# Experts in fp32: single products on rows and weights as they are loaded, with weight buffers four deep

## The chip, the core and the metric

The kernel runs on one core of a Trainium2 chip. TensorE multiplies, ScalarE, VectorE and GpSimd do the rest, SyncE issues transfers; each engine works through its own queue and waits on semaphores. The metric is the device time of one execution in microseconds (us).

## The reference

The input is x, 8 x 256 x 512 (2048 tokens of D = 512), and a condition of 8 x 512. All is fp32. Layer 0 is attention and a quantised feed-forward layer; layer 1 is a GRU over the tokens and then a mixture of experts. Only the last is changed:

```
topk_idx, topk_w = _route(x, router_weight, e_bias)     # 8 of 64 experts for each token
buf = zeros((E, CAP, H)).at[flat_e, p].add(x[rows] * valid)   # E = 64, CAP = 256 rows per expert
g = einsum('ech,ehi->eci', buf, w_gate)                 # H = 512, I = 176
u = einsum('ech,ehi->eci', buf, w_up)
y = einsum('eci,eih->ech', silu(g) * u, w_down)
out = zeros((n, H)).at[rows].add(y[flat_e, p] * topk_w) + silu(x @ sh_gate) * (x @ sh_up) @ sh_down
```

In this problem the kernel sees the 2048 tokens as rows; every expert has 256 slots, 128 slots in each of two halves.

## The kernel before

The program has four stages, one after the other: layer 0, the GRU, the router with the shared MLP, and the experts. The first two are not touched.

**Router** (`router`). It loads, among others, the gate/up and down weights of experts 0 and 1 ahead of time (`ahead`, `load_gate_up`, `load_down`). For each of 16 tiles of 128 tokens it turns the hidden rows into token-major form (`turn_rows`, L1280): eight 128x128 bf16 transposes, four of the high halves of the values and four of the low ones, into one PSUM bank, which ScalarE copies out (L1370). So a row lies in the DRAM tensor `hs_rows` as 512 bf16 high halves and 512 bf16 low halves, with 64 routing weights behind them.

**Experts** (`experts`). 64 experts, one after the other, written as periods of an expert each; the middle ones lie in a hardware loop of four. What one expert e passes through:

1. GpSimd gathers its 256 rows by index from `hs_rows` (L1608), two transfers into `xg`, three experts ahead.
2. TensorE transposes them (`turn_x`, L1644): 8 bf16 transposes for each half. ScalarE copies the first half out of PSUM (L1710), VectorE the second (L1779), into `xgT`.
3. SyncE loads the weights into `wgu` and `wdn`, two buffers of each. ScalarE casts them to bf16 high parts (L1699, L1706), VectorE subtracts to get the low parts (L1768, L1774).
4. TensorE multiplies gate and up (`gate_up`, L1660): 3 column groups x 4 chunks of the 512 x the 3 products hi*hi, hi*lo, lo*hi, so 36 bf16 products of 256 columns.
5. ScalarE's sigmoid (L1716), VectorE's SiLU and product with up (L1784, L1792, L1793), and the split of the result into two bf16 halves (L1723, L1798).
6. TensorE multiplies down (`down`, L1675): 2 halves x 2 row groups (112 and 64) x 3, so 12 bf16 products of 512 columns.
7. ScalarE weighs the result by the routing weight (L1731) into `y`, and GpSimd scatter-adds it to `out_rows` (L1619). It does not issue the scatters of an expert before both of the last expert's have landed.

On TensorE one period is gate_up(e), turn_x(e+1), down(e-1). There is one `xgT`, so gate_up(e+1) needs both copies of step 2. All waits are written by hand with semaphores; each engine's order is that of its `period` function.

Of the kernel before, what the change touches and what calls it, by code (L numbers as in the profile page):

```python
# [31 lines left out]
RING = 4  # L32
CUT = (slice(0, IA), slice(IA, I))
# [32 lines left out]
class Kernel:  # L66
# [988 lines left out]
    def ahead(self, ctx):  # L1055

        nc = self.nc
        self.wgu = [ctx.enter_context(nc.sbuf_tensor(f"wgu{s}", [P, KC, 2 * I], F32)) for s in range(2)]
        self.wdn = [ctx.enter_context(nc.sbuf_tensor(f"wdn{s}", [IA, 2, D], F32)) for s in range(2)]
        self.slot_tok = ctx.enter_context(nc.sbuf_tensor("slot_tok", [P, NU], I32))  # L1060
        self.gu_ld = [ctx.enter_context(nc.semaphore(f"e_gu_ld{s}")) for s in range(2)]
        self.dn_ld = [ctx.enter_context(nc.semaphore(f"e_dn_ld{s}")) for s in range(2)]
# [15 lines left out]
    def router(self, ctx):  # L1078
# [80 lines left out]
        RW, DN = bank[5][:].bitcast(BF16), bank[6:8]  # L1159
# [14 lines left out]
        with nc.Block() as block:  # L1174
            @block.sync
            def _(sp):
# [5 lines left out]
                for s in range(2):  # L1182
                    self.load_gate_up(sp, s, s)
                    self.load_down(sp, s, s)
# [53 lines left out]
            def _(pe):  # L1238
# [93 lines left out]
            def _(act):  # L1332
# [17 lines left out]
                for c in range(NC):  # L1350
# [14 lines left out]
                    for t in range(CT):  # L1365
# [4 lines left out]
                        nc.scalar.copy(rows[t][:].bitcast(BF16), RW).then_inc(row_ready, 1)  # L1370
# [145 lines left out]
    def experts(self, ctx):  # L1516

        nc, io, ident, bank = self.nc, self.io, self.ident, self.bank
# [8 lines left out]
        identb = sb("identb_e", [P, P], BF16)  # L1527
        xg = [[sb(f"xg{r}_{h}", [P, D + E]) for h in range(2)] for r in range(RING)]
        wgu_part = [[sb(f"wgu_{n}{s}", [P, KC, 2 * I], BF16) for n in ("hi", "lo")] for s in range(2)]
        wdn_part = [[sb(f"wdn_{n}{s}", [IA, 2, D], BF16) for n in ("hi", "lo")] for s in range(2)]  # L1530
# [3 lines left out]
        ah = sb("ah", [IA, 2, CAP])  # L1534
        ahT = [[sb(f"ahT_{n}{s}", [IA, 2, CAP], BF16) for n in ("hi", "lo")] for s in range(2)]
        y = [[sb(f"y{s}_{h}", [P, D]) for h in range(2)] for s in range(2)]

        id_ready = sem("id_ready")
# [3 lines left out]
        blanked = sem("blanked")  # L1542
        gu_hi, gu_split, dn_hi, dn_split = sem("gu_hi"), sem("gu_split"), sem("dn_hi"), sem("dn_split")
        xT_done, xT_act, xT_dve, gu_done = sem("xT_done"), sem("xT_act"), sem("xT_dve"), sem("gu_done")
        sig_ready, gs_ready, ah_ready, a_hi, a_ready = (
            sem("sig_ready"), sem("gs_ready"), sem("ah_ready"), sem("a_hi"), sem("a_ready"))
        y_done, y_ready, act_turn = sem("y_done"), sem("y_ready"), sem("act_turn")

        XT = [bank[h][:].bitcast(BF16) for h in range(2)]
        GH, GT = bank[2:4], bank[4:6]  # L1550
        DN = bank[6:8]


        PARTS = ((0, 0), (0, 1), (1, 0))
# [26 lines left out]
        with nc.Block() as block:  # L1581
            @block.sync
            def _(sp):
                for s in range(2):
                    sp.wait_ge(gu_split, s + 1)
                    self.load_gate_up(sp, 2 + s, s)

                def refill(n, s, more):
                    sp.wait_ge(dn_split, n + 1)
                    self.load_down(sp, n + 2, s)  # L1590
                    if more:
                        sp.wait_ge(gu_split, n + 3)
                        self.load_gate_up(sp, n + 4, s)

                with sp.Fori(0, E // 2 - 2) as m:
                    for s in range(2):
                        refill(m * 2 + s, s, True)
                for s in range(2):
                    refill(E - 4 + s, s, False)
# [33 lines left out]
            def _(pe):  # L1633
                pe.wait_ge(id_ready, 1)

                def turn_x(t, ahead):
                    r = (t.r + ahead) % RING
                    for h in range(2):
                        pe.wait_ge(gathered[r][h], t.rounds(RING, ahead) * 16 + 16)
                        parts = xg[r][h][:, 0:D].bitcast(BF16)  # L1640
                        for part in range(2):
                            for k in range(KC):
                                at = (part * KC + k) * P
                                last = nc.tensor.transpose(XT[h][:, at:at + P], parts[:, part * D + k:(part + 1) * D:KC],  # L1644
                                                           identb[:])
                        last.then_inc(xT_done, 1)

                def gate_up(t):
                    e, s = t.number(), t.r % 2
                    pe.wait_ge(gu_split, e + 1)  # L1650
# [4 lines left out]
                    for out, cols in ((GH[s][0:IA, 0:CAP], slice(0, IA)),  # L1655
                                      (GH[s][:, CAP:2 * CAP], slice(IA, IA + P)),
                                      (GT[s][0:IA, 0:CAP], slice(IA + P, 2 * I))):
                        for k in range(KC):
                            for i, j in PARTS:
                                last = nc.tensor.matmul(out, wgu_part[s][j][:, k, cols], xgT[:, i, k, :],  # L1660
                                                        start=(k == 0 and (i, j) == PARTS[0]),
                                                        stop=(k == KC - 1 and (i, j) == PARTS[-1]))
                    last.then_inc(gu_done, 1)

                def down(t, ahead):
                    e, s = t.number(ahead), (t.r + ahead) % 2
                    pe.wait_ge(a_ready, e + 1)
                    pe.wait_ge(dn_split, e + 1)
                    for h in range(2):
                        if t.within(ahead - 1):  # L1670
                            pe.wait_ge(y_ready, e * 2 + h - 1)
                        for c in range(2):
                            rows = CUT[c].stop - CUT[c].start
                            for i, j in PARTS:
                                last = nc.tensor.matmul(DN[h][:], ahT[s][i][0:rows, c, h * P:(h + 1) * P],  # L1675
                                                        wdn_part[s][j][0:rows, c, :],
                                                        start=(c == 0 and (i, j) == PARTS[0]),
                                                        stop=(c == 1 and (i, j) == PARTS[-1]))
# [14 lines left out]
            def _(act):  # L1693
                def split_gu(t, ahead):
                    s = (t.r + ahead) % 2
                    act.wait_ge(gu_ld[s], t.rounds(2, ahead) * 16 + 16)
                    if t.within(ahead - 2):
                        act.wait_ge(gu_done, t.number(ahead - 2) + 1)
                    nc.scalar.copy(wgu_part[s][0][:], wgu[s][:]).then_inc(gu_hi, 1)  # L1699

                def split_dn(t, ahead):
                    s = (t.r + ahead) % 2
                    act.wait_ge(dn_ld[s], t.rounds(2, ahead) * 32 + 32)
                    if t.within(ahead - 2):
                        act.wait_ge(y_done, t.number(ahead - 2) * 2 + 2)
                    nc.scalar.copy(wdn_part[s][0][:], wdn[s][:]).then_inc(dn_hi, 1)  # L1706

                def keep_x(t, ahead):
                    act.wait_ge(xT_done, t.number(ahead) * 2 + 1)
                    nc.scalar.copy(xgT[:, :, :, 0:P], XT[0].rearrange("p (a k q) -> p a k q", a=2, k=KC)).then_inc(xT_act, 1)  # L1710
# [7 lines left out]

# [163 lines left out]
```

## Time and profile before

| | us |
|---|---|
| runs | 2333.06, 2339.52, 2351.09 (median 2339.52) |
| profiled execution | 2336.33 |
| its span, first to last instruction | 2334.4 |
| expert stage in it, from the first gate/up product to the end | 1719.4 to 2334.4 |
| mean granted TensorE clock | 0.926 |

The profile tells for each instruction when it started, how long it took and what its engine had waited for. Busy shares say how full an engine is, not what bounds the kernel; that is read from the waits and from the distance between equal instructions of two experts. A TensorE record lasts longer than the distance to the next one, as products are pipelined, so costs are read from starts. TensorE's weight loads (PEld) run beside its products.

### The profile page before, as it was taken

What the parts mean: (1) busy time and instruction counts of PE and PEld (TensorE: products, weight loads), DVE (VectorE), ACT (ScalarE), POOL (GpSimd) and SP (SyncE); (2) the same over time, 40 slices, a digit from 0 to 9 for tenths busy, and PEclk for the clock granted to TensorE, in tenths of its full rate; (3) what the DMA queues carried; (4) which work ended last, traced back from release to release, by engine and by line L of the source; (5) the groups of instructions that cost most, each with busy time, mean ns of one, the idle gap of its engine ahead of it and who ended that gap; (6) DMA issues with size and microseconds to landing.
All of it is one profiled execution on the core that took longest, in us unless ns stands there. A gap on an engine that the chain in (4) does not pass through costs nothing. (4 is left out here: it accounts for less than half of the span.)

```text
span 2334.4 us, 99860 instructions
## 1 busy us (share of the span) xinstructions
PE 2068.6 (89%) x42482; PEld 1372.7 (59%) x42501; DVE 1342.0 (57%) x3280; ACT 821.5 (35%) x1691; POOL 767.9 (33%) x995
## 2 busy tenths in 40 slices
PE   3998888988759999999999999979879898889986
PEld 2544444444327777777777777745456566556654
DVE  3345556555546666666666666674535656566563
ACT  1222323213212222222222222233245556666553
POOL 0000000000032333333333333322146766776674
PEclk9799999999869999999999999976579999999997
DMA  6000000001021111111111111131159999999996
GB/s 242 33 1 0 0 0 0 0 0 38 17 27 21 20 25 21 25 23 23 23 22 24 22 24 21 25 111 52 49 162 224 243 221 243 238 234 243 228 238 125
DMA packets 95972, 191.95 MB, mean 82 GB/s; under 512 B 14320, under 2 KB 41352, under 8 KB 95928
## 3 DMA queue, kind: packets, MB, share of 16 engines
q1 hardware_dynamic: 64856, 116.64, 19.8%
q0 software_dynamic: 28672, 71.32, 14.6%
q10 hardware_dynamic: 2400, 3.42, 0.4%
q8 instruction: 26, 0.43, 0.1%
q14 instruction: 18, 0.15, 0.0%
HBM read 127.39 MB, written 43.58 MB: 73 GB/s over the span
## 5 line engine op out<-in xcount | busy, mean ns | idle before, releaser
L848 PE MATMUL bank<-whi,hx 128*8 128x128 bf16 (+1 forms) x20480 | 483.4, 222 | 12.3 <-issue 8.2
L848 PEld LDWEIGHTS bank<-whi,hx 128*8 128x8 bf16 (+1 forms) x20480 | 361.0, 114 | 116.7 <-DVE hx L986 113.7
L848 PE MATMUL bank<-wlo,hx 128*8 128x128 bf16 (+1 forms) x12288 | 308.9, 219 | 0.6 <-issue 0.6
L1619 POOL DMA_INDIRECT out_rows<-y,slot_tok x128 | 236.4, 1847 | 166.9 <-DMA out_rows<-y,slot_tok 77.9
L1660 PE MATMUL bank<-xgT,wgu_hi 128*112 128x256 bf16 (+1 forms) x1536 | 275.1, 281 | 2.2 <-DVE xgT L1779 2.2
L827 PE MATMUL bank<-w_in,xc 128*128 (+1 forms) x528 | 231.7, 522 | 6.2 <-ACT gq L906 6.2
L999 POOL COPY xT<-hx 128x32 f32 x256 | 61.9, 242 | 531.1 <-DVE hx L986 531.1
L848 PEld LDWEIGHTS bank<-wlo,hx 128*8 128x8 bf16 (+1 forms) x12288 | 214.0, 95 | 0.7 <-issue 0.7
L1660 PE MATMUL bank<-xgT,wgu_lo 128*112 128x256 bf16 (+1 forms) x768 | 214.2, 279 | 0.0
L919 ACT ACTIVATE dr<-rT 128x32 f32<-128x32 f32 x256 | 67.8, 265 | 398.1 <-DVE rT L971 398.1
L971 DVE STREAM_TRANSPOSE rT<-bank 128x128 f32<-128x128 f32 x256 | 81.2, 317 | 219.3 <-PE bank L848 219.3
L1660 PEld LDWEIGHTS bank<-xgT,wgu_hi 128*112 128x112 bf16 (+1 forms) x1536 | 178.8, 122 | 37.9 <-issue 30.5
L1608 POOL DMA_INDIRECT xg<-hs_rows,slot_tok x128 | 173.4, 1355 | 48.4 <-issue 32.3
L1768 DVE TENSOR_TENSOR wgu_lo<-wgu,wgu_hi 128x1408 bf16<-128x1408 f32 x64 | 104.1, 1627 | 97.4 <-ACT wgu_hi L1699 97.2
L1644 PE MATMUL bank<-identb_e,xg 128*128 128x128 bf16 x1024 | 79.5, 223 | 65.8 <-DMA xg<-hs_rows,slot_tok 65.7
L1731 ACT ACTIVATE y<-bank,xg 128x512 f32<-128x512 f32 x128 | 87.9, 687 | 135.5 <-PE bank L1675 135.3
L831 PE MATMUL bank<-whh,pick 128*128 (+1 forms) x514 | 115.5, 225 | 16.4 <-DMA whh<-parts 8.5
L439 PE MATMUL bank<-w_in,xnT 128*128 128x512 f32 x256 | 116.3, 614 | 10.3 <-DVE xnT L618 10.3
L921 ACT ACTIVATE dh<-t 128x32 f32<-128x32 f32 x256 | 66.3, 259 | 164.3 <-DVE t L976 164.3
L644 DVE TENSOR_REDUCE nmax<-bank 128x2 f32<-128x512 f32 x128 | 79.6, 686 | 67.7 <-PE bank L369 67.7
L694 POOL CAST nmb<-nmax 128x8 bf16<-128x8 f32 x32 | 7.0, 217 | 328.3 <-DVE nmax L644 328.3
L976 DVE TENSOR_TENSOR_SCAN t<-dr,nT 128x128 f32<-128x128 f32 x256 | 108.7, 425 | 8.7
(286 smaller groups left out, 3886.5 us busy)
## 6 DMA issues: line engine op xcount, KB each, us to landing
wgu<-in_w_gate_up SPq DMA_DIRECT2D x64, 704.0 KB, 4.6
whh<-parts SPq DMA_DIRECT2D x207, 96.0 KB
wdn<-in_w_down SPq DMA_DIRECT2D x64, 224.0 KB, 4.3
wdn<-in_w_down SPq DMA_DIRECT2D x64, 128.0 KB, 5.1
x<-in_x SPq DMA_DIRECT2D x4, 1024.0 KB, 20.9
hs_rows<-rows SPq DMA_DIRECT2D x16, 256.0 KB, 2.3
out_rows<-x SPq DMA_DIRECT2D x16, 256.0 KB, 2.0
w_in<-in_W_qkv SPq DMA_DIRECT2D x1, 3072.0 KB, 26.0
```

The costliest lines, as they stand in the source:

```text
L439: last = nc.tensor.matmul(S[2 * h + s][:], xnT[:, k, h * P:(h + 1) * P], wqkv[:, k, s * D:(s + 1) * D], start=(k == 0), stop=(k == KC - 1))
L644: nc.vector.tensor_reduce(nmax[:, n // HPC, :, n % HPC], S[n % HPC][:].rearrange("p (h k) -> p h k", h=TB), AX.X, ALU.max, negate=True).th ...
L827: nc.tensor.matmul(into[:, 0:QW], x[:, k, :], wih[:, k, bass.ds(slot * QW, QW)], start=first, stop=(k == KC - 1)).then_inc(unit_done, 1)
L831: nc.tensor.matmul(into[:, 0:P], onehot[:].rearrange("p j c -> p (j c)"), gseed[:, bass.ds(at + gate * P, P)], start=True, stop=False)
L848: last = nc.tensor.matmul(into[32 * j:32 * j + rows, 0:P], hk, part[:, k, at:at + P], start=False, stop=(a + 1 == len(passes) and k == KC ...
L971: nc.vector.transpose(rT[:].rearrange("p k r -> p (k r)"), R[:, 0:P]).then_inc(rT_done, 1)
L976: nc.vector.tensor_tensor_scan(t2[:].rearrange("p i s -> p (i s)"), dr[:].rearrange("p i s -> p (i s)"), nT[:].rearrange("p i s -> p (i s) ...
L1608: nc.gpsimd.indirect_dma_start(xg[e % RING][h][:], None, self.hs_rows, bass.IndirectOffsetOnAxis(slot_tok[:, u:u + 1].bitcast(U32), 0)).th ...
L1619: nc.gpsimd.indirect_dma_start(self.out, bass.IndirectOffsetOnAxis(slot_tok[:, u:u + 1].bitcast(U32), 0), y[e % 2][h][:], None, compute_op ...
L1660: last = nc.tensor.matmul(out, wgu_part[s][j][:, k, cols], xgT[:, i, k, :], start=(k == 0 and (i, j) == PARTS[0]), stop=(k == KC - 1 and ( ...
L1731: nc.scalar.activation(y[r % 2][h][:], DN[h][:], ACT.Copy, scale=xg[r][h][:, bass.ds(e + D, 1)]).then_inc(y_ready, 1)
L1768: nc.vector.tensor_tensor(wgu_part[s][1][:], wgu[s][:], wgu_part[s][0][:], ALU.subtract).then_inc(gu_split, 1)
```

## The change

The experts' products are made in fp32 on the values as they come. The splits of weights, rows and inner values go, with their bf16 buffers; the buffers of `wgu` and `wdn` are four deep, two of them loaded in the router stage as before (`EARLY`). SyncE refills buffer r for expert e+4 when gate_up(e), and for the down weights down(e), is done. The rows are stored in `hs_rows` as fp32: four fp32 transposes of a tile instead of eight bf16 ones; the rows of `w_gate_up` are laid out on the host to suit. On TensorE down(e-1) now stands before turn_x(e+1), and on ScalarE both weighings stand before the copy of the transposed rows.

```diff
 (router)
-                    for part in range(2):
-                        for k in range(KC):
-                            at = (part * KC + k) * P
-                            last = nc.tensor.transpose(RW[:, at:at + P], hT_part[part][:, k, of_tile(c, t)], identb[:])
+                    for k in range(KC):
+                        last = nc.tensor.transpose(RW[:, k * P:(k + 1) * P], hT[:, k, of_tile(c, t)], ident[:])
...
-                        nc.scalar.copy(rows[t][:].bitcast(BF16), RW).then_inc(row_ready, 1)
+                        nc.scalar.copy(rows[t][:], RW).then_inc(row_ready, 1)
...
 (experts)
+        self.wgu += [sb(f"wgu{s}", [P, KC, 2 * I]) for s in range(EARLY, RING)]
+        self.wdn += [sb(f"wdn{s}", [IA, 2, D]) for s in range(EARLY, RING)]
...
-        xgT = sb("xgT", [P, 2, KC, CAP], BF16)
+        xgT = sb("xgT", [P, KC, CAP])
...
 (SyncE)
+                for s in range(EARLY, RING):
+                    self.load_gate_up(sp, s, s)
+                    self.load_down(sp, s, s)
+                with sp.Fori(0, E // RING - 1) as q:
+                    for r in range(RING):
+                        sp.wait_ge(gu_done, q * RING + (r + 1))
+                        self.load_gate_up(sp, q * RING + (r + RING), r)
+                        sp.wait_ge(y_done, q * (2 * RING) + (2 * r + 2))
+                        self.load_down(sp, q * RING + (r + RING), r)
...
 (TensorE, turn_x)
-                        for part in range(2):
-                            for k in range(KC):
-                                at = (part * KC + k) * P
-                                last = nc.tensor.transpose(XT[h][:, at:at + P], parts[:, part * D + k:(part + 1) * D:KC],
-                                                           identb[:])
+                        for k in range(KC):
+                            last = nc.tensor.transpose(XT[h][:, k * P:(k + 1) * P], xg[r][h][:, k * P:(k + 1) * P], ident[:])
 (gate_up)
-                    pe.wait_ge(gu_split, e + 1)
+                    pe.wait_ge(gu_ld[t.r], t.rounds(RING) * 16 + 16)
...
-                            for i, j in PARTS:
-                                last = nc.tensor.matmul(out, wgu_part[s][j][:, k, cols], xgT[:, i, k, :],
...
+                            last = nc.tensor.matmul(out, wgu[t.r][:, k, cols], xgT[:, k, :],
+                                                    start=(k == 0), stop=(k == KC - 1))
 (down)
...
-                            for i, j in PARTS:
-                                last = nc.tensor.matmul(DN[h][:], ahT[s][i][0:rows, c, h * P:(h + 1) * P],
...
+                            last = nc.tensor.matmul(DN[h][:], ah[r % 2][0:rows, c, h * P:(h + 1) * P],
+                                                    wdn[r][0:rows, c, :], start=(c == 0), stop=(c == 1))
 (TensorE, period)
                     gate_up(t)
+                    if t.within(-1):
+                        down(t, -1)
                     if t.within(1):
                         turn_x(t, 1)
-                    if t.within(-1):
-                        down(t, -1)
 (ScalarE, period)
                     gate(t)
+                    if t.within(-1):
+                        weigh(t, -1, 0)
+                        weigh(t, -1, 1)
                     if t.within(1):
                         keep_x(t, 1)
-                    if t.within(-1):
-                        weigh(t, -1, 0)
-                    keep_inner(t)
-                    if t.within(-1):
-                        weigh(t, -1, 1)
-                    if t.within(2):
-                        split_gu(t, 2)
-                    if t.within(1):
-                        split_dn(t, 1)
```

TensorE's queue at the end of a gate_up and through the rest of the period, before; the transposes into `bank` from `xg` come first, the down products behind them, and then the next expert's gate_up begins:

```order
L1660 MATMUL bank<-xgT,wgu_hi 112x256
L1644 MATMUL bank<-identb_e,xg_0 128x128 x8
L1644 MATMUL bank<-identb_e,xg_1 128x128 x8
L1675 MATMUL bank<-wdn_hi,ahT_hi 128x512
L1675 MATMUL bank<-wdn_lo,ahT_hi 128x512
L1675 MATMUL bank<-wdn_hi,ahT_lo 128x512
...
L1660 MATMUL bank<-xgT,wgu_hi 112x256
```

The same place in the changed kernel, from one gate_up to the next (L1634 is gate_up, L1647 down, L1620 turn_x):

```order
L1634 MATMUL bank<-xgT,wgu 112x256 x4
L1634 MATMUL bank<-xgT,wgu 128x256 x4
L1634 MATMUL bank<-xgT,wgu 112x256 x4
L1647 MATMUL bank<-wdn,ah 128x512 x4
L1620 MATMUL bank<-ident,xg_0 128x128 x4
L1620 MATMUL bank<-ident,xg_1 128x128 x4
L1634 MATMUL bank<-xgT,wgu 112x256 x4
```

The transposes have moved behind the down products, and the product that reads their copies follows them directly. ScalarE's queue in a period, before, at the same place:

```order
L1716 ACTIVATE sig_e<-bank 112x512
L1710 COPY xgT<-bank 128x8x128
L1731 ACTIVATE y_0<-bank,xg_0 128x512
L1723 CAST ahT_hi<-ah 112x512
L1731 ACTIVATE y_1<-bank,xg_1 128x512
L1699 CAST wgu_hi<-wgu 128x1408
L1706 CAST wdn_hi<-wdn 112x1024
```

And in the changed kernel, where L1672 is the sigmoid, L1681 the weighing and L1666 the copy of the transposed rows:

```order
L1672 ACTIVATE sig_e<-bank 112x512
L1681 ACTIVATE y_0<-bank,xg_0 128x512
L1681 ACTIVATE y_1<-bank,xg_1 128x512
L1666 COPY xgT<-bank 128x4x128
```

The copy has moved from second place behind both weighings, and the three casts are gone.

## Rows read from the trace of the kernel before

**Rows 1.** The page: span, TensorE's busy time, the last chain by line.
```profile
span 2334.4 us, 99860 instructions
PE 2068.6 (89%) x42482; PEld 1372.7 (59%) x42501; DVE 1342.0 (57%) x3280; ACT 821.5 (35%) x1691; POOL 767.9 (33%) x995
DMA out_rows<-y,slot_tok 13%; POOL out_rows L1619 5%; DMA xg<-hs_rows,slot_tok 2%; PE bank L1660 2%; PE bank L1675 2%; PE bank L1644 0%; ACT y L1731 0%; POOL xg L1608 0%; DVE xgT L1779 0%; POOLq L1618 0%; DVE gs_e L1784 0%; ACT sig_e L1716 0%; ACTq L1731 0%; ACTq L1730 0%; ACTq L1729 0%
```
**Rows 2.** Windows: window, us, busy of five engines, clock, DMA share, GB/s.
```profile
1900.00:2000.00 100.00, 87.91 (x691) 59.58 (x690) 60.87 (x77) 60.24 (x77) 71.48 (x44) 1.00 0.96 238
```
**Rows 3.** Waits of 1700 to 2300: who, releaser, total us, times, longest.
```profile
POOL out_rows L1619 <- DMA out_rows<-y,slot_tok: 69.5, 31, 3.9
PE bank L1644 <- DMA xg<-hs_rows,slot_tok: 65.7, 73, 6.0
```
**Rows 4.** Timeline of TensorE: start, us, then the instruction.
```profile
1719.43 0.43 PE L1660 MATMUL bank<-xgT,wgu_hi 128*112 128x256 bf16 x1 [0.88 <-DVE xgT L1779]
...
2297.91 0.32 PE L1660 MATMUL bank<-xgT,wgu_hi 128*112 128x256 bf16 x1
...
2302.77 0.38 PE L1675 MATMUL bank<-wdn_hi,ahT_hi 112*128 112x512 bf16 x1
2302.99 0.38 PE L1675 MATMUL bank<-wdn_lo,ahT_hi 112*128 112x512 bf16 x1
...
2305.46 0.38 PE L1675 MATMUL bank<-wdn_hi,ahT_lo 64*128 64x512 bf16 x1
2305.77 0.32 PE L1660 MATMUL bank<-xgT,wgu_hi 128*112 128x256 bf16 x1
```
**Rows 5.** Timeline of the router stage: TensorE's transposes of one tile, ScalarE's copy.
```profile
1654.61 0.61 PE L1280 MATMUL bank<-identb_r,hT_hi 128*128 128x128 bf16 x4
...
1655.44 0.63 PE L1290 MATMUL bank<-shd_hi,ahT_rhi 112*128 112x512 bf16 x1
...
1655.68 1.01 ACT L1370 COPY rows<-bank 128x1024 bf16<-128x1024 bf16 x1 [0.38 <-PE bank L1280]
```
**Rows 6.** Line L428 in 50 to 60: ns min/median/max, first and last start.
```profile
L428 PE MATMUL bank<-ident,xr x8: 421/421/474, 56.7 to 58.2; 128*128 128x128 f32 x8
```
**Rows 7.** Groups by line: ScalarE's copy out of PSUM in layer 0.
```profile
L540 ACT COPY v<-bank 128x512 f32<-128x512 f32 x16 | 9.4, 586 | 28.7 <-PE bank L447 28.7
```
**Rows 8.** Timeline: a weight load in a dense run of fp32 products.
```profile
139.92 0.19 PEld L447 LDWEIGHTS bank<-w_in,xnT 128*128 128x128 f32 x1 [0.24 <-issue]
```
**Rows 9.** Line L1244 in 1534 to 1538, columns as in group 6.
```profile
L1244 PE MATMUL bank<-wr,xT x16: 420/421/475, 1534.7 to 1537.9; 128*128 128x64 f32 x16
```
**Rows 10.** Line L458 in 83 to 86, columns as in group 6.
```profile
L458 PE MATMUL bank<-ident,qkn x16: 272/273/273, 83.4 to 85.1; 128*128 128x128 f32 x16
```
**Rows 11.** Groups by line: VectorE's copy of one fp32 PSUM bank.
```profile
L242 DVE COPY krow<-bank 128x512 f32<-128x512 f32 x1 | 0.7, 692 | 3.0 <-PE bank L270 3.0
```
**Rows 12.** Chain at the start of the stage: start, us, what.
```profile
1711.76 5.71 DMA xg<-hs_rows,slot_tok
...
1719.30 0.14 issue
```
**Rows 13.** The page's transfers: count, KB each, us to landing.
```profile
wgu<-in_w_gate_up SPq DMA_DIRECT2D x64, 704.0 KB, 4.6
```
**Rows 14.** Windows: the start of the stage.
```profile
1716.00:1724.00 8.00, 5.61 (x30) 4.75 (x31) 2.22 (x2) 0.09 (x1) 4.41 (x5) 0.50 0.88 284
```
**Rows 15.** Timeline of GpSimd at the end.
```profile
2316.53 1.56 POOL L1619 DMA_INDIRECT out_rows<-y,slot_tok  x1 [0.30 <-issue]
2322.26 1.55 POOL L1619 DMA_INDIRECT out_rows<-y,slot_tok  x1 [4.17 <-DMA out_rows<-y,slot_tok]
2324.12 1.56 POOL L1619 DMA_INDIRECT out_rows<-y,slot_tok  x1 [0.30 <-issue]
```
**Rows 16.** A fall of the clock: timeline of TensorE, then the window behind it.
```profile
2159.95 0.64 PE L1644 MATMUL bank<-identb_e,xg 128*128 128x128 bf16 x8 [1.33 <-DMA xg<-hs_rows,slot_tok]
2161.00 0.66 PE L1644 MATMUL bank<-identb_e,xg 128*128 128x128 bf16 x8 [0.42 <-DMA xg<-hs_rows,slot_tok]
...
2162.00:2172.00 10.00, 10.00 (x37) 5.14 (x36) 4.60 (x6) 4.08 (x5) 7.40 (x5) 0.51 0.92 195
```

More of the change, by code:

```diff
@@ L32 @@
 RING = 4
+EARLY = 2
 CUT = (slice(0, IA), slice(IA, I))
@@ L1181, in _ @@
                     sp.dma_start(shd[0:CUT[c].stop - CUT[c].start, c, :], io["sh_down"][CUT[c], :]).then_inc(ld_dn, 16)
-                for s in range(2):
+                for s in range(EARLY):
                     self.load_gate_up(sp, s, s)
@@ L1516, in experts @@
     def experts(self, ctx):
[L1518 removed]
+        nc, ident, bank = self.nc, self.ident, self.bank
         def sb(name, shape, dt=F32):
@@ L1658, in gate_up @@
                         for k in range(KC):
-                            for i, j in PARTS:
-                                last = nc.tensor.matmul(out, wgu_part[s][j][:, k, cols], xgT[:, i, k, :],
-                                                        start=(k == 0 and (i, j) == PARTS[0]),
-                                                        stop=(k == KC - 1 and (i, j) == PARTS[-1]))
+                            last = nc.tensor.matmul(out, wgu[t.r][:, k, cols], xgT[:, k, :],
+                                                    start=(k == 0), stop=(k == KC - 1))
                     last.then_inc(gu_done, 1)
                 def down(t, ahead):
-                    e, s = t.number(ahead), (t.r + ahead) % 2
-                    pe.wait_ge(a_ready, e + 1)
-                    pe.wait_ge(dn_split, e + 1)
+                    e, r = t.number(ahead), (t.r + ahead) % RING
+                    pe.wait_ge(ah_ready, e + 1)
+                    pe.wait_ge(dn_ld[r], t.rounds(RING, ahead) * 32 + 32)
                     for h in range(2):
@@ L1693, in _ @@
             def _(act):
[L1694 to L1706, printed above, removed]
                 def keep_x(t, ahead):
                     act.wait_ge(xT_done, t.number(ahead) * 2 + 1)
-                    nc.scalar.copy(xgT[:, :, :, 0:P], XT[0].rearrange("p (a k q) -> p a k q", a=2, k=KC)).then_inc(xT_act, 1)
+                    nc.scalar.copy(xgT[:, :, 0:P], XT[0][:].rearrange("p (k q) -> p k q", k=KC)).then_inc(xT_act, 1)
                 def gate(t):
@@ L1717, in gate @@
                                          ).then_inc(sig_ready, 1)
-                def keep_inner(t):
-                    act.wait_ge(ah_ready, t.number() + 1)
-                    if t.within(-2):
-                        act.wait_ge(y_done, t.number(-2) * 2 + 2)
-                    nc.scalar.copy(ahT[t.r % 2][0][:], ah[:]).then_inc(a_hi, 1)
                 def weigh(t, ahead, h):
@@ L1760, in _ @@
             def _(dve):
-                for s in range(2):
-                    nc.vector.memset(wdn[s][64:IA, 1, :], 0.0).then_inc(blanked, 1)
-                nc.vector.memset(ah[64:IA, 1, :], 0.0).then_inc(blanked, 1)
-                def split_gu(t, ahead):
-                    s = (t.r + ahead) % 2
-                    dve.wait_ge(gu_hi, t.number(ahead) + 1)
-                    nc.vector.tensor_tensor(wgu_part[s][1][:], wgu[s][:], wgu_part[s][0][:], ALU.subtract
-                                            ).then_inc(gu_split, 1)
-                def split_dn(t):
-                    s = t.r % 2
-                    dve.wait_ge(dn_hi, t.number() + 1)
-                    nc.vector.tensor_tensor(wdn_part[s][1][:], wdn[s][:], wdn_part[s][0][:], ALU.subtract
-                                            ).then_inc(dn_split, 1)
                 def keep_x(t, ahead):
                     dve.wait_ge(xT_done, t.number(ahead) * 2 + 2)
-                    nc.vector.tensor_copy(xgT[:, :, :, P:2 * P], XT[1].rearrange("p (a k q) -> p a k q", a=2, k=KC)
+                    nc.vector.tensor_copy(xgT[:, :, P:2 * P], XT[1][:].rearrange("p (k q) -> p k q", k=KC)
                                           ).then_inc(xT_dve, 1)
@@ L1858, in lay_out @@
     both = np.concatenate([gate, up[:, :, IA:], up[:, :, :IA]], axis=2)
-    a["w_gate_up"] = np.ascontiguousarray(both.reshape(E, KC, KC, 32, 2 * I).transpose(0, 2, 1, 3, 4)).reshape(E, D, 2 * I)
+    a["w_gate_up"] = np.ascontiguousarray(both.reshape(E, KC, KC, 32, 2 * I).transpose(0, 1, 3, 2, 4)).reshape(E, D, 2 * I)
     a["routerT"] = state_rows(np.asarray(inputs["L1_ffn_router_weight"]).T)
```

78 lines of the change are left out of this document (15 added, 63 removed).

## The prediction

> **What bounds the kernel now.** I began with the page's totals and its chain [rows 1]. TensorE is busy for 89% of the span, but the chain that ended last belongs to the scatter-adds: 13% of the span is their landing, 5% their issue, all of it in the expert stage, while TensorE's expert lines have 2% each. So the busy share does not name the limit of the stage that is changed. Next, that stage by windows [rows 2]: at full clock TensorE is busy 88% of the time, the DMA engines 96%. The list of waits [rows 3] says the same from the other side: GpSimd waits for scatters to land, TensorE for gathered rows, and TensorE never waits for expert weights. The pace: the first gate/up product starts at 1719.43 and that of expert 63 at 2305.77 [rows 4], so (2305.77 - 1719.43)/63 = 9.31 us per expert. Left alone, TensorE needs less: expert 62's product starts at 2297.91 and expert 63's at 2305.77 with no wait between [rows 4], 7.86 us. TensorE has some 1.45 us of slack per expert, filled by transfers.
>
> The question is therefore what TensorE's own period becomes: up to 9.31 us a longer one is free, above it each added microsecond counts 63 times.
>
> **Parts that cost or give nothing.** The splits of weights and inner rows (two casts on ScalarE, three subtractions on VectorE per expert) go. They lie beside the products, and nobody on the path waits for them in the run of [rows 4]. Worth: zero to the transfers' slack, and TensorE becomes the bound, so zero. Four weight buffers cure a wait that does not exist [rows 3]; zero. The bytes are unchanged: at 0.96 of 9.31 us the transfers fill 8.9 us per expert [rows 2], and TensorE's new period covers them; if it did not, 8.9 us would be the pace. In the router stage 8 bf16 transposes of a tile become 4 of fp32. At half clock the eight take 1655.44 - 1654.61 = 0.83 us [rows 5]; fp32 ones came (58.2 - 56.7)/7 = 0.21 apart, 0.86 for four (their 0.421 us against 0.273 in [rows 10] tells the half clock) [rows 6]: equal. ScalarE's copy of the rows gets shorter (1.01 to 0.59, [rows 5, 7]) but TensorE paces that loop; I take 0, bounds -0.42 x 16 = -7 us and +2.
>
> **TensorE's fp32 work.** There are fp32 products in layer 0 to read. The line L447 makes 4 products for each of 2 halves in each of 8 batches, 64, and the trace has 128 records: an fp32 product is two records. In a dense run a weight load takes 0.19 us and the next one starts 0.24 us after its end [rows 8], so one record of 512 columns takes 0.43 us and covers the load. A bf16 product of 512 columns takes 0.22 (2302.77 to 2302.99) [rows 4]. So fp32 costs four bf16 products where three stood. Per expert, start to start:
> - gate and up: 12 products = 24 records of 256 columns. No dense fp32 row of that width exists; the bounds are streaming, 0.43/2 = 0.215, and the load where that is the longer: with 64 columns at half clock the records come (1537.9 - 1534.7)/15 = 0.21 apart [rows 9], 0.11 at full clock. Streaming is the longer: 24 x 0.215 = 5.16 us (36 x 0.109 = 3.9 before).
> - down: 4 products = 8 records of 512 columns, 3.44 us, and four changes between 112, 64 and 128 rows. Such a change costs 0.10 today: 2305.46 to 2305.77 is 0.31 where 0.21 is the rule [rows 4]. I take 4 x 0.10; bounds 0 and the whole fp32 load, 0.19 each. 3.84 us (3.00 before).
> - transposes: an fp32 transpose is one record; 16 start within 85.1 - 83.4 us, 0.11 apart [rows 10]. Eight: 0.88 us.
>
> That sums to 9.88 us without any wait, already above 9.31.
>
> **The wait that the new order opens.** Before, the transposes of expert e+1 stand ahead of the down products of e-1, and those 3.0 us hide the copies out of PSUM. In the new order the transposes come last, the next gate/up product follows at once, and it needs both copies. After the last transpose is issued: its pipeline tail 0.27 - 0.11 = 0.16 [rows 10]; the copy of 128x512 fp32, 0.69 [rows 11]; and 0.14 until the product starts [rows 12]. Together 0.99 us. ScalarE's half is no later: its last weighing (0.69) starts some 0.3 after the down products are issued and its copy takes 0.59 [rows 7]: 1.6 us after them, while VectorE's copy ends 0.88 + 0.16 + 0.69 = 1.73 after them. Queued behind the wait are all of TensorE's products; nothing else is behind, since gate, SiLU and scatter belong to earlier experts. Bounds: 0.59 for the copy (ScalarE's rate) takes off 0.10; an fp32 load that stands bare after the wait adds 0.19.
>
> **Sum.** Period 5.16 + 3.84 + 0.88 + 0.99 = 10.87 us, bounds 10.37 and 11.42; times 63 = 684.8 us. Start: SyncE now sends the loads of experts 2 and 3 at once, beside the first gather, which today takes 5.71 us to land [rows 12]. Their gate/up part, 2 x 704 KB [rows 13], fills 5 to 6 us at 238 to 284 GB/s [rows 2, 14]; I take +2 us, bounds 0 and +5: first product at 1721.4. It begins at half clock as now (PEclk 0.50 in 1716 to 1724, [rows 14]), about 5 us, costing 2.5. Expert 63's product then starts at 1721.4 + 684.8 + 2.5 = 2408.7. End: y of expert 62 is whole 5.16 + 3.84 + 0.16 + 0.14 + 0.69, about 10.0 us later, 2418.7; from the issue of its second scatter to the next expert's first 5.73 us (2316.53 to 2322.26), then 1.86, then 10.28 to the end of the span (2324.12 to 2334.4) [rows 1, 15]: 2436.6. The profiled execution lies 1.9 us above its span (2336.33 against 2334.4): **2438 us**, 102 above its own 2336.3 and 4.2% above the median of the runs, 2339.5, which is 3 us higher. With the bounds of the period (-31, +35), start and router, 2398 to 2478.
>
> **Rivals.**
> - *The clock falls at the new pause.* Four falls lie inside the stage today; one is at 2160: a pause of 1.33 us and one of 0.42 in 2.5 us for late rows, then 10 us at 0.51 [rows 16]. My pause leaves TensorE idle 0.83 us, once per expert, and today it idles 12% of [rows 2] without a fall. That speaks against, its regularity for. A fall loses half of 10 us: one in every ten experts gives 6 x 5 = 31, **2469**; 13%. At every expert 63 x 5 gives 2750; 2%. The Trainium skill (TensorE: Matmul & The Clock Gate, "HAM oscillation — how this bites in real kernels") tells of waits for transfers that throttle the array again and again; the fall in [rows 16] agrees for a late gather, and no row has a pause like the new one.
> - *Late rows on top.* TensorE waited 65.7 us for gathers [rows 3]. Slack in the transfers should end it, but if half stays, +33: **2471**; 7%.
> - *Transfers stay the limit: not slower.* TensorE stays hidden if its period is at most 9.31, 1.56 us under my sum: the pause gone and records 0.57 us cheaper. Then start and end leave 2338, and with the transfers at their 8.9 us, 63 x 0.4 less, 2313. Records of 256 columns at one pass instead of two would do it; [rows 8] speak against it at 512. 3% for each. The same page ("Back-to-back issue gap") gives 131 ns for a 512-column product in a stream; by it 16 passes of the down product would be 2.1 us, and the sum 1.3 us less per expert, an estimate, some 2354. This trace has 0.22 for the bf16 product, so the row decides.
> - *Bare fp32 loads.* If 0.19 stood in front of each of 24 records, 4.6 us per expert: 2725. [rows 8, 9] show loads under products; 2%.
>
> **Numbers.** Forecast 70%, rivals 15, 7, 6 and 2. Range: 2390 to 2485, the forecast's own bounds, the milder clock case and the late rows; about 2 in 10 is left out. A measurement of this kernel can tell about 1% from no change. Faster by over 1%: 0.04; within 1%: 0.04; slower by over 1%: 0.92.
>
> **What would show it.** In the new profile: 24, 8 and 8 records per expert at 0.21, 0.43 and 0.11 us; TensorE waiting about 1 us per expert for VectorE's copy of xgT; a distance of 10.9 us between gate/up products; DMA share falling to about 0.8; no wait for gathers or weights, and GpSimd idle for y rather than for landings. It is wrong if the distance is below 10.4 (a record or the pause is cheaper), above 11.4 (loads or row changes are bare), or if the granted clock in the stage leaves the 0.95 to 1.0 of now.

## The result and the profile after

The changed kernel takes 2465.03 us (median of 4 runs, 2460.16 to 2466.35), the kernel before 2336.29 in the same comparison: ratio 1.054, 95% interval 1.048 to 1.059. It is 5.4% slower; the forecast was 4.2% slower, 2438 us within 2390 to 2485.

The page of the changed kernel, its totals and its last chain by engine and by line, beside [rows 1]:

```profile
span 2462.6 us, 95971 instructions
PE 2200.7 (89%) x40882; PEld 1420.0 (58%) x40901; DVE 1126.7 (46%) x3085; ACT 610.7 (25%) x1498; POOL 689.9 (28%) x995
...
PE 25%; issue 2%; ACT 1%; DVE 1%; DMA 1%; POOL 0%; ACTq 0%; POOLq 0%
PE bank L1634 14%; PE bank L1647 10%; ACT xgT L1666 1%; PE bank L1620 1%; DVE xgT L1701 1%; DMA xg<-hs_rows,slot_tok 0%; DMA out_rows<-y,slot_tok 0%; POOL out_rows L1600 0%; ACT y L1681 0%; ACTq L1680 0%; ACTq L1669 0%; ACTq L1681 0%; POOL xg L1589 0%; ACTq L1671 0%; DVE gs_e L1706 0%
```

TensorE's busy share is 89% as before, and tells nothing. The chain tells the change: it was scatters landing, now it is TensorE's gate/up (L1634) and down products (L1647), 24% of the span, and the scatters have 0%. ScalarE and VectorE lost 211 and 215 us of work, for which TensorE had not waited in [rows 3].

A window of the expert stage (us, then busy time of TensorE, its weight loads, VectorE, ScalarE and GpSimd, the granted clock, DMA share, GB/s) to set beside [rows 2], and waits (who, releaser, total us, times, longest), GpSimd's from 1700 to 2460 and TensorE's from 1750 to 2400:

```profile
2000.00:2100.00 100.00, 92.25 (x358) 56.95 (x356) 18.55 (x33) 21.74 (x36) 46.69 (x36) 1.00 0.73 193
```
```profile
POOL out_rows L1600 <- ACT y L1681: 330.7, 60, 22.8
...
POOL out_rows L1600 <- DMA out_rows<-y,slot_tok: 14.7, 3, 6.1
```
```profile
PE bank L1634 <- ACT xgT L1666: 34.9, 42, 0.8
PE bank L1634 <- DVE xgT L1701: 15.6, 16, 1.0
```

The DMA share has fallen from 0.96 to 0.73, and GpSimd waits for results (330.7 us) where it waited for landings (69.5 us from 1700 to 2300 in [rows 3]). TensorE no longer waits for gathered rows in the running stage; it waits for the two copies of the transposed rows. The clock stands at 1.00.

One period in the timeline of the changed kernel (start, us, instruction, idle before it and releaser):

```profile
2003.44 5.02 PEld L1634 LDWEIGHTS bank<-xgT,wgu 128*112 128x112 f32 x24 [1.04 <-ACT xgT L1666]
2003.47 5.41 PE L1634 MATMUL bank<-xgT,wgu 128*112 128x256 f32 x24 [0.83 <-ACT xgT L1666]
...
2008.71 4.18 PE L1647 MATMUL bank<-wdn,ah 112*128 112x512 f32 x8
...
2012.82 1.09 PE L1620 MATMUL bank<-ident,xg 128*128 128x128 f32 x8
...
2013.69 0.58 ACT L1666 COPY xgT<-bank 128x512 f32<-128x512 f32 x1
2013.95 0.69 DVE L1701 COPY xgT<-bank 128x512 f32<-128x512 f32 x1 [2.71 <-PE bank L1620]
...
2014.75 5.40 PE L1634 MATMUL bank<-xgT,wgu 128*112 128x256 f32 x24 [0.83 <-ACT xgT L1666]
```

Read from start to start: gate and up 5.24 us, down 4.11, transposes and pause 1.93; together 11.28. The records are as many as forecast (24, 8 and 8). The profile puts the pause down to ScalarE's copy, but that ends at 2014.27, and VectorE's at 2014.64, 0.11 before the product: VectorE's is the last one. Every fourth period has a pause that is 0.14 longer, and takes 11.42.

The whole stage adds up as follows (first gate/up product at 1719.13, that of expert 63 at 2434.07):

| | before | after |
|---|---|---|
| from the slot numbers' last instruction (1709.0; 1705.8) to the first product | 10.4 | 13.3 |
| 63 periods | 586.3 (9.31 each) | 714.9 (11.35 each) |
| from product 63 to the end of the span | 28.6 | 28.5 |
| sum | 625.4 | 756.8 |

The stage takes 131 us more. As it also began 3.2 us earlier in this execution, the span is 128 us longer, and the medians differ by 129. The mean period, 11.35, is a little over 11.28: the first two together take 1.2 us more than twice 11.28 (half clock and a longer first wait, less the down products that the first period does not have), and the rest of the 4 us is mostly the longer pause of every fourth:

```profile
2026.03 5.41 PE L1634 MATMUL bank<-xgT,wgu 128*112 128x256 f32 x24 [0.83 <-ACT xgT L1666]
...
2037.45 5.43 PE L1634 MATMUL bank<-xgT,wgu 128*112 128x256 f32 x24 [0.97 <-DVE xgT L1701]
```

### The profile page after: what moved, and what is told of

It reads as the page before. It is cut to its first block and busy times, and to the rows that moved or that the text cites. A ratio compares the mean times of both kernels' runs of the same rounds, so it can differ in the third digit from the quotient of the medians.

```text
span 2462.6 us, 95971 instructions
## 1 busy us (share of the span) xinstructions
PE 2200.7 (89%) x40882; PEld 1420.0 (58%) x40901; DVE 1126.7 (46%) x3085; ACT 610.7 (25%) x1498; POOL 689.9 (28%) x995
## 5 line engine op out<-in xcount | busy, mean ns | idle before, releaser
L1634 PE MATMUL bank<-xgT,wgu 128*112 128x256 f32 (+1 forms) x1536 | 350.0, 385 | 57.5 <-ACT xgT L1666 34.9
L1634 PEld LDWEIGHTS bank<-xgT,wgu 128*112 128x112 f32 (+1 forms) x1536 | 275.7, 183 | 120.7 <-ACT xgT L1666 43.6
L1600 POOL DMA_INDIRECT out_rows<-y,slot_tok x128 | 204.5, 1598 | 376.2 <-ACT y L1681 330.7
L1647 PE MATMUL bank<-wdn,ah 112*128 112x512 f32 (+1 forms) x512 | 267.8, 630 | 0.0
L1706 DVE TENSOR_TENSOR gs_e<-bank,sig_e 112x512 f32<-112x512 f32 x64 | 44.2, 691 | 402.2 <-ACT sig_e L1672 402.2
L1647 PEld LDWEIGHTS bank<-wdn,ah 112*128 112x128 f32 (+1 forms) x512 | 81.1, 187 | 150.4 <-issue 146.3
L1589 POOL DMA_INDIRECT xg<-hs_rows,slot_tok x128 | 127.3, 994 | 48.4 <-issue 38.7
L1672 ACT ACTIVATE sig_e<-bank 112x512 f32<-112x512 f32 x64 | 38.2, 597 | 389.9 <-PE bank L1634 389.9
L1681 ACT ACTIVATE y<-bank,xg 128x512 f32<-128x512 f32 x128 | 87.9, 687 | 185.9 <-PE bank L1647 185.9
L1701 DVE COPY xgT<-bank 128x512 f32<-128x512 f32 x64 | 44.3, 691 | 183.2 <-PE bank L1620 183.2
```

The source lines that it names most:

```text
L1589: nc.gpsimd.indirect_dma_start(xg[e % RING][h][:], None, self.hs_rows, bass.IndirectOffsetOnAxis(slot_tok[:, u:u + 1].bitcast(U32), 0)).th ...
L1600: nc.gpsimd.indirect_dma_start(self.out, bass.IndirectOffsetOnAxis(slot_tok[:, u:u + 1].bitcast(U32), 0), y[e % 2][h][:], None, compute_op ...
L1634: last = nc.tensor.matmul(out, wgu[t.r][:, k, cols], xgT[:, k, :], start=(k == 0), stop=(k == KC - 1))
L1647: last = nc.tensor.matmul(DN[h][:], ah[r % 2][0:rows, c, h * P:(h + 1) * P], wdn[r][0:rows, c, :], start=(c == 0), stop=(c == 1))
L1681: nc.scalar.activation(y[r % 2][h][:], DN[h][:], ACT.Copy, scale=xg[r][h][:, bass.ds(e + D, 1)]).then_inc(y_ready, 1)
```

## The experiments

Every ratio is to the kernel before, as it ran in the same comparison; its median was 2336.3 us beside the changed kernel, 2350.6 beside the next four kernels and 2340.6 beside the last four, so a difference of some us between two comparisons says little. The changed kernel ran in the first comparison only. The stages ahead of the experts scatter too: the slot numbers are ready between 1699.0 and 1709.9 us over all profiles. So, where a small difference counts, the length of the stage in the profiles is given beside it, from the first to the last start of a gate/up product: 720.0 us in the changed kernel (1719.1 to 2439.1), 590.2 in the kernel before (1719.4 to 2309.6).

### Which part of the period is the pause: the old order in the changed kernel

```diff
 (TensorE)          gate_up(t)
+                    turn_x(t, 1)
                     down(t, -1)
-                    turn_x(t, 1)
 (ScalarE)          gate(t)
+                    keep_x(t, 1)
                     weigh(t, -1, 0)
                     weigh(t, -1, 1)
-                    keep_x(t, 1)
```

> The changed kernel with one thing put back: TensorE transposes the next expert's rows ahead of the down products again, and ScalarE copies them ahead of its two weighings. Theory (the pause behind the transposes is 1.05 us of each 11.28 us period, 2012.82 to 2014.75 less 0.88): the copies go under the 4.1 us of down products, the period becomes about 10.3 to 10.4 us, the time 2465 - 63 x 0.95 = about 2405. Rival (the period is held by something else, transfers or VectorE's queue, so that the pause only moves): 2450 to 2465. A third possibility, that the row changes of the down products cost more in this order, would leave it between the two.

Measured: 2397.22 us, ratio 1.020 (1.014 to 1.025), 68 us less than the changed kernel's 2465. A period of it, TensorE's timeline:

```profile
2002.74 5.43 PE L1634 MATMUL bank<-xgT,wgu 128*112 128x256 f32 x24
2008.01 1.04 PE L1620 MATMUL bank<-ident,xg 128*128 128x128 f32 x8
2008.89 4.18 PE L1647 MATMUL bank<-wdn,ah 112*128 112x512 f32 x8
2013.00 1.33 PE L1634 MATMUL bank<-xgT,wgu 128*112 128x256 f32 x5
```

No row has an idle time before it; the period is 2013.00 - 2002.74 = 10.26 us, 1.02 less, and 63 x 1.02 = 64 us; from first to last start the stage takes 654.1 us, 66 less. The pause accounts for about 64 of the 131 us that the stage lost; what is left, 10.26 - 9.31 = 0.95 us of each period, is the products.

### Which part is the change of row counts: both row groups 112 high

```diff
+                for r in range(RING):
+                    nc.vector.memset(wdn[r][64:IA, 1, :], 0.0).then_inc(blanked, 1)
+                for s in range(2):
+                    nc.vector.memset(ah[s][64:IA, 1, :], 0.0).then_inc(blanked, 1)
...
-                            last = nc.tensor.matmul(DN[h][:], ah[r % 2][0:rows, c, h * P:(h + 1) * P],
-                                                    wdn[r][0:rows, c, :], start=(c == 0), stop=(c == 1))
+                            last = nc.tensor.matmul(DN[h][:], ah[r % 2][:, c, h * P:(h + 1) * P],
+                                                    wdn[r][:, c, :], start=(c == 0), stop=(c == 1))
```

> The changed kernel with both row groups of the down product 112 rows high, the second one's 48 extra rows being zeros, so that TensorE never changes its row count there. Theory (a change of the row count leaves the next fp32 weight load bare, 0.17 us, four times per expert): down falls from 4.11 to about 3.45 us, the time by 63 x 0.66 = 42 to about 2423. Rival (the missing 0.27 us per expert is the fp32 record's own length in this stage): no change, 2465.

Measured: 2425.58 us, ratio 1.031 (1.026 to 1.036), 39 us less than the changed kernel. The weight loads (PEld) show it. First the changed kernel, then this one, in the down products of one expert:

```profile
2009.66 0.29 PEld L1647 LDWEIGHTS bank<-wdn,ah 64*128 64x128 f32 x2 [0.76 <-issue]
2010.71 0.30 PEld L1647 LDWEIGHTS bank<-wdn,ah 112*128 112x128 f32 x2 [0.76 <-issue]
2011.77 0.29 PEld L1647 LDWEIGHTS bank<-wdn,ah 64*128 64x128 f32 x2 [0.76 <-issue]
2012.82 0.86 PEld L1620 LDWEIGHTS bank<-ident,xg 128*128 128x128 f32 x8 [0.76 <-issue]
```
```profile
2008.56 0.19 PEld L1649 LDWEIGHTS bank<-wdn,ah 112*128 112x128 f32 x1 [0.24 <-issue]
2008.98 0.19 PEld L1649 LDWEIGHTS bank<-wdn,ah 112*128 112x128 f32 x1 [0.24 <-issue]
2009.41 0.19 PEld L1649 LDWEIGHTS bank<-wdn,ah 112*128 112x128 f32 x1 [0.24 <-issue]
...
2010.70 0.14 PEld L1623 LDWEIGHTS bank<-ident,xg 128*128 128x128 f32 x1 [0.24 <-issue]
```

With one row count the loads come every 0.43 us, each under the record before it; the step from 112 to 128 rows at 2010.70 is covered too. Where the count changes from or to 64, TensorE's loader stands idle for 0.76 us, until the records of the old count have streamed, and two loads follow. From one such load to the next it is 1.05 us instead of 0.86: 0.19 more, the length of one load, which nothing covers. The down products take 2011.13 - 2007.69 = 3.44 us here, in the timeline of TensorE:

```profile
2007.69 3.60 PE L1649 MATMUL bank<-wdn,ah 112*128 112x512 f32 x8
2011.13 1.04 PE L1623 MATMUL bank<-ident,xg 128*128 128x128 f32 x8
```

That is 0.67 less than 4.11. From the first transpose to the next expert's product it is 1.87 us here (2000.58 to 2002.45) and 1.93 in the changed kernel: the last change, from 64 to 128 rows, shows 0.06 of its cost there. Together 0.73 us, or 0.18 for each of the four changes; 63 x 0.73 = 46 us. The stage is 45 us shorter (674.6), the median time 39.

The kernel before has the same gap between bf16 products:

```profile
1903.69 0.09 PEld L1675 LDWEIGHTS bank<-wdn_hi,ahT_hi 64*128 64x128 bf16 x1 [0.42 <-issue]
```

The loader was idle for 0.42 us, and the load that stands bare takes 0.09 to 0.10, which is what a change costs there.

### Both together

> The changed kernel with both repairs: the transposes ahead of the down products again, and both row groups of the down product 112 rows high. Theory (TensorE is the bound until its period reaches what the transfers need): 5.24 + 3.44 + 0.88 = 9.6 us per expert, 63 x 0.7 less than the reordered kernel's 10.3, about 2355, with the DMA share at 0.9 or more. Rival (the transfers and the serial scatters, which gave 9.31 us with more slack on TensorE, already cost something at 9.6): period 9.8 to 10.0 and 2365 to 2380.

Measured: 2351.03 us, ratio 1.0045 (1.0024 to 1.0067). TensorE's timeline and the window (columns as above):

```profile
2002.69 5.34 PE L1637 MATMUL bank<-xgT,wgu 128*112 128x256 f32 x24
2007.87 1.04 PE L1623 MATMUL bank<-ident,xg 128*128 128x128 f32 x8
2008.75 3.60 PE L1649 MATMUL bank<-wdn,ah 112*128 112x512 f32 x8
2012.18 1.03 PE L1637 MATMUL bank<-xgT,wgu 128*112 128x256 f32 x4
```
```profile
1800.00:2200.00 400.00, 400.00 (x1685) 282.27 (x1685) 95.06 (x171) 103.05 (x169) 219.28 (x170) 1.00 0.90 231
```

TensorE is busy for 400 of 400 us, at a period of 9.49 us (9.54 over the stage). The transfers, at a share of 0.90, take nothing from it: the rival's 2365 to 2380 did not come. So fp32 products can be had for half a percent, but this version does not beat the kernel before, and of the versions that compute everything the best ratio to the kernel before is 0.995 (the new order in bf16, below). Fp32 gate/up beside bf16 down products was not tried.

### The depth of the weight buffers

```diff
-        self.wgu += [sb(f"wgu{s}", [P, KC, 2 * I]) for s in range(EARLY, RING)]
-        self.wdn += [sb(f"wdn{s}", [IA, 2, D]) for s in range(EARLY, RING)]
...
-                for s in range(EARLY, RING):
-                    self.load_gate_up(sp, s, s)
-                    self.load_down(sp, s, s)
-                with sp.Fori(0, E // RING - 1) as q:
-                    for r in range(RING):
+                with sp.Fori(0, E // EARLY - 1) as q:
+                    for r in range(EARLY):
```

> The changed kernel with weight buffers two deep instead of four, refilled when the expert before has used them. Theory (no wait for weights in either kernel, the depth gives nothing): 2465, within 0.5%, perhaps 2 to 3 us less because fewer loads run beside the first gather. Rival (the depth hides part of the fp32 cost): TensorE waits for weights, slower by 15 us or more.

Measured: 2460.56 us, ratio 1.046 (1.041 to 1.051): 4 us less than with four, as expected, and from first to last start the stage is equal (720.6 against 720.0). The period is the same, 2011.29 - 2000.01 = 11.28 us in its timeline:

```profile
2000.01 5.41 PE L1629 MATMUL bank<-xgT,wgu 128*112 128x256 f32 x24 [0.83 <-ACT xgT L1661]
...
2011.29 1.95 PE L1629 MATMUL bank<-xgT,wgu 128*112 128x256 f32 x8 [0.83 <-ACT xgT L1661]
```

What differs is the start. The chain (start, us, what) of the first gather's second half, in the changed kernel and in this one, beside [rows 12]:

```profile
1708.59 8.50 DMA xg<-hs_rows,slot_tok
```
```profile
1709.28 3.70 DMA xg<-hs_rows,slot_tok
```

8.50 us with the loads of two experts beside it, 5.71 in the kernel before, which sends one gate/up load 1 us after this gather, and 3.70 with none. These are single transfers, but the stage's start says the same in every profile: from the start of the slot numbers' last instruction to the first product it is 13.1 to 13.9 us in the five fp32 kernels with four buffers, 10.7 to 11.1 in the four bf16 kernels, and 8.8 here.

### Does the kernel before have the slack: its bf16 products in the new order

Only the order of TensorE's three blocks is changed, and the copies are moved on ScalarE and VectorE, behind all but the splits of the next weights (VectorE's also behind one of the down weights):

```diff
 (TensorE, kernel before)   gate_up(t)
+                            down(t, -1)
                             turn_x(t, 1)
-                            down(t, -1)
```

> The kernel before (bf16 halves) with only the new order of TensorE's work: down products first, transposes last, and the copies behind the other work on ScalarE and VectorE. Theory (TensorE had about 1.45 us of slack per expert under the transfers): the pause of about 1.0 to 1.3 us is swallowed by it, 2336 to 2355. Rival (a pause on TensorE always adds to the end): 63 x 1.0 = 63 us more, about 2400.

Measured: 2338.56 us, ratio 0.995 (0.991 to 0.999). The pause is there, in TensorE's waits from 1750 to 2250:

```profile
PE bank L1660 <- DVE xgT L1779: 52.7, 51, 1.0
PE bank L1644 <- DMA xg<-hs_rows,slot_tok: 9.3, 7, 2.5
```

1.0 us for nearly every expert, and it costs no time: the waits for gathered rows are 9.3 us in these 500 us, against 65.7 in the 600 us of [rows 3]. The same pause that costs 64 us in the fp32 kernel costs nothing that the runs show here. In the profiled executions the stage is 11 us longer than before (601.0 against 590.2); with one profile of each that is not told from scatter, and it is far from 64.

### And is the slack TensorE's alone: the kernel before with even rows

The down products of the kernel before read 112 rows in both groups; the extra ones are zeros already.

```diff
-                                last = nc.tensor.matmul(DN[h][:], ahT[s][i][0:rows, c, h * P:(h + 1) * P],
-                                                        wdn_part[s][j][0:rows, c, :],
+                                last = nc.tensor.matmul(DN[h][:], ahT[s][i][:, c, h * P:(h + 1) * P],
+                                                        wdn_part[s][j][:, c, :],
```

> The kernel before (bf16 halves) with both row groups of the down product 112 rows high; the extra rows are zeros there already. TensorE's own period falls by about 0.4 us (four changes of 0.10). Theory (TensorE has slack, transfers set the pace): no change, within 0.5% of the kernel before. Rival (TensorE sets the pace of the kernel before): 63 x 0.4 = 25 us, 1.1% faster.

Measured: 2336.20 us, ratio 0.999 (0.996 to 1.001). The change that is worth 39 us in the fp32 kernel is worth nothing here: TensorE's waits for gathered rows, 52.4 us from 1750 to 2250 in the kernel before, are 72.4 here, so what it saved it waited. TensorE was not what the kernel before waited for.

### Bytes or serial scatters: few down weights

In both kernels the down loads of most experts carry 8 rows instead of 112 and 64; all instructions on the engines stay, and most experts multiply by stale down weights.

```diff
-            rows = CUT[c].stop - CUT[c].start
+            rows = CUT[c].stop - CUT[c].start if isinstance(e, int) else 8
```

The kernel before:

> The kernel before with 8 rows instead of 112 and 64 in the down weight loads from expert 2 on, so 0.32 MB of some 2.2 MB less to move per expert; the down weights of most experts are stale, all the work on the engines is the same. Theory (bytes set the pace of the kernel before): the period falls from 9.31 us to TensorE's own 7.9 to 8.1, 75 to 90 us faster, about 2255. Rival (the scatters that wait for each other set it, not the bytes): the period stays at 9 us or above, at most 20 us faster. In between, both hold it.

Measured: 2302.39 us, ratio 0.983 (0.979 to 0.988): 34 to 38 us faster, in between. Its gate/up products (first and last start, ns min/median/max) give the period, (2278.2 - 1721.0 - 3.8)/63 = 8.78 us, where 3.8 is the length of a block:

```profile
L1661 PE MATMUL bank<-xgT,wgu_hi x1536: 272/273/461, 1721.0 to 2278.2; 128*112 128x256 bf16 x128, 128*128 128x256 bf16 x64
```

and its chain from 1950 to 2100, by line:

```profile
by line: DMA out_rows<-y,slot_tok 58.7%; issue 24.3%; POOL out_rows L1620 17.1%; POOL xg L1609 1.3%
```

The period did not fall to TensorE's 7.9. With 0.33 of 2.2 MB, 15% of the bytes, gone, the scatters still wait for each other, at 8.8 us. My theory, bytes alone, was too simple: bytes take part, and so does GpSimd's serial queue of scatters and gathers. How much each has of the 9.31 us is not separated. The scatters did not land sooner with fewer bytes (median 5.8 us before, 5.9 here, from 1750 to 2250), the gathers did (5.8 and 4.8).

There is a rival that no run tests: GpSimd's own instructions are longer in the bf16 kernels. From 1750 to 2250, in the kernel before, this one and the changed kernel (count, busy us, mean ns, idle us before and what ended it):

```profile
L1619 POOL DMA_INDIRECT out_rows<-y,slot_tok x107 | 196.3, 1834 | 125.9 <-DMA out_rows<-y,slot_tok 61.5 <-issue 52.9 <-ACT y L1731 11.5
L1608 POOL DMA_INDIRECT xg<-hs_rows,slot_tok x108 | 146.2, 1353 | 32.9 <-issue 27.1 <-ACT y L1731 5.5 <-DMA out_rows<-y,slot_tok 0.3
L1620 POOL DMA_INDIRECT out_rows<-y,slot_tok x114 | 194.1, 1703 | 128.2 <-issue 110.6 <-ACT y L1732 10.2 <-DMA out_rows<-y,slot_tok 7.4
L1609 POOL DMA_INDIRECT xg<-hs_rows,slot_tok x114 | 144.4, 1267 | 35.0 <-issue 18.9 <-ACT y L1732 16.1
L1600 POOL DMA_INDIRECT out_rows<-y,slot_tok x88 | 140.7, 1599 | 243.9 <-ACT y L1681 214.1 <-issue 25.0 <-DMA out_rows<-y,slot_tok 4.8
L1589 POOL DMA_INDIRECT xg<-hs_rows,slot_tok x88 | 87.6, 995 | 26.8 <-issue 26.8
```

Two of each per expert are 6.37, 5.94 and 5.19 us. The long ones run beside VectorE's work of the splits: a gather at 1904.77 took 1.87 us beside the subtraction L1774 (1904.53 to 1905.74), the next one, at 1906.94, 0.97. So up to 1.2 us of each 9.31 may be GpSimd held up by splits that the change removes, and 0.43 of the 0.53 us that the fewer bytes won may lie there too. That is read from the profiles, not shown by a run.

The changed kernel with the same cut:

> The changed kernel with the same cut in the down weight loads (8 rows instead of 112 and 64 from expert 4 on). Theory (TensorE sets its pace, the transfers are covered): no change, 2465, the period 11.3 us. Rival (transfers still take part through contention): 10 us faster or more.

Measured: 2467.01 us, ratio 1.054 (1.050 to 1.058): nothing, as expected, and the stage takes 719.8 us against 720.0. The same bytes are worth 1.7% before and 0 after.

## Why the prediction was right, and where its terms were off

The mechanism held: TensorE's fp32 period is above what the transfers need, so all of the excess counts 63 times. The forecast span was 2436.6 us, the measured one 2462.6, 26 us more. By its own steps:

- **Row changes, 4 x 0.10: this is the term that was mis-sized.** They cost 0.73 us (0.67 in the down products, 0.06 behind them), 0.33 more than taken: 63 x 0.33 = 21 of the 26 us. I had both ends (0 and the whole fp32 load, 0.19) and took 0.10, the cost read between bf16 products. But 0.10 is the length of a bf16 load, not a constant of the change of rows: what stands bare is the next load, and the fp32 one takes 0.19. Nearest in kind was not nearest in size; the reason for the 0.10 decided, and the even-rows experiment showed it.
- **Products, 5.16 us for gate and up: measured 5.24**, 5 us in all. The records themselves are nearly right: without a wait ahead, in the kernel with both repairs, 24 take 5.18 (2002.69 to 2007.87), 0.216 each. The other 0.06 comes only behind the pause, where I had left a bare load in the bounds and at zero in the sum.
- **Transposes and pause, 0.88 + 0.99 = 1.87: measured 1.87** with even rows and 1.93 here, the 0.06 being of the row change above. The copy took the forecast 0.69 and VectorE's half was the late one. That every fourth pause is 0.14 longer was not foreseen, 2 to 3 us in all.
- **Start: +2 us taken, +2.9 measured**, the first gather landing later; within the bounds. The stage itself began 3.2 us earlier, so the first product came 2.3 us before its forecast. That was luck, and it hid some 3 us of the miss.
- **Half clock at the start:** the first two gate/up blocks took 7.3 and 6.9 us, together 3.8 above 5.24 each, where 2.5 were taken. The first period has no down product, which my 63 equal periods overlooked; with its longer wait, the first two periods come to 1.2 us over the steady ones.
- **Router, 0 us:** from its first product to the slot numbers it takes 174.0 us before (1534.7 to 1708.7) and 173.8 after (1531.7 to 1705.5). Right. The slot numbers' scatter of 11 us over all profiles lies ahead of the router, so the 3.2 us by which the changed kernel's stage began earlier are no gain.
- **End:** 28.5 us instead of 27.9.
- **Depth of the buffers:** zero, as forecast; two buffers do as well. **The splits:** taken at zero because TensorE becomes the bound, which it does. No run removes them alone, and GpSimd's longer instructions leave open whether they were worth nothing to the old pace.
- **"8.9 us would be the pace" of the transfers alone** was not shown: with 15% fewer bytes the period stayed at 8.8 us, so something beside the bytes holds the pace there, which my text left out. Nor is 8.9 us a constant of these bytes: the share times the period is 0.73 x 11.28 = 8.2 us in the changed kernel and 0.90 x 9.49 = 8.5 with both repairs. The share of about 0.8 that I forecast came as 0.73.

Of the rivals, the clock did not fall at the new pause: 1.00 in every window from 1800 to 2400, with TensorE idle for 8% of the time in pieces of 0.83 to 0.99 us. Late rows were gone. The Trainium skill's 131 ns for a 512-column product in a stream (TensorE: Matmul & The Clock Gate, "Back-to-back issue gap") is not met in this case: a down product takes 0.86 us in a dense run, 0.215 for each of the four bf16 products that the prediction set it equal to, and the measurement decides. Fp32 loads under records of the same row count stayed covered, with 24 loads in 5.02 us for gate and up.

## What to carry to other kernels

Ask of an engine that is 90% busy what its own period would be without waits, and compare that with the pace. Slack of 1.45 us made a 1.0 us pause and a 0.4 us saving worth nothing in one kernel. In the other the same pause cost 64 us, and the same saving, larger in fp32, was worth 39 to 45. When a change makes the engine the bound, every small wait in its order becomes real at once: put independent products between a transpose and the product that reads its copy, and keep the row count of neighbouring products equal, with zero rows if need be. Take the price of a stall from what it is made of (here the length of the next weight load), not from its size in another data type. And before bytes are called the limit, add up the own time of the engine that issues the transfers, too.

## What the runs showed of the hardware

- A change of the row count from 112 to 64, back, or from 64 to 128 leaves the next weight load uncovered. In fp32 the loader idles 0.76 us instead of 0.24, and the cost is 0.18 us for a load of 0.19; in bf16 it idles 0.42, and the cost is 0.10 for a load of 0.10. Among products of 112 rows, and from 112 to 128, the loads are covered. Padding 64 rows to 112 with zeros gained 39 us where TensorE was the bound, and nothing where it was not.
- An fp32 product of 256 columns against 112 or 128 weights takes two records of 0.216 us, its 0.18 us load hidden; one of 512 columns two of 0.43.
- A gather of 128 rows took 3.70, 5.71 and 8.50 us to land, with no large load beside it, with one, and with those of two experts.
- Pauses of 0.83 to 0.99 us in every 11.3 us left the granted clock at 1.00 from 1800 to 2400.
- GpSimd's scatter and gather instructions took 1.60 and 1.00 us in the changed kernel, and 1.83 and 1.35 on average in the kernel before, the long ones beside VectorE's work.
